# A gated two-layer kernel on eight cores: the row of biases by distance is made earlier, in another PSUM bank; gates and the fp8 weight's parameters come later in the order

## The chip, the cores and the metric

The kernel runs on the eight cores of one Trainium2 chip. Each core computes one of eight sequences, with no exchange between cores. The metric is the device time in microseconds (us) of the slowest core. The median of three runs before the change is 69.82 us (69.77 to 69.92). Differences of under 0.2% (0.14 us) can't be told from no change by this measurement.

## The reference, cut to what matters

Per core there are 256 tokens of width 128 and a context of the same size. Four blocks follow each other, each gated and added to the stream:

```
x = x + tanh(g_xattn[0]) * causal_attention(layernorm(x), ctx, ctx)              # 16 heads of 8
x = x + tanh(g_ffn[0])   * fp8_linear(layernorm(x), weight, weight_scale, bias)
x = x + tanh(g_xattn[1]) * attention(layernorm(x) @ wq, ctx @ wk, ctx @ wv, bias_by_distance) @ wo
x = x + tanh(g_ffn[1])   * top2_of_8_experts(layernorm(x), wg, w1, w3)
```

The bias of the third block depends only on the head and on the distance between query and key: 32 buckets of distance, a table `rel_bias` of 32 x 16. The kernel multiplies the exponentials of the scores by `exp(bias)`, so it needs `exp(rel_bias)` spread over all distances and then over the [128 x 384] tiles of each head.

## The kernel before, in words

Attention is done per half `c` of the tokens (128 queries) and per unit `u` of heads. Layer 0's first half works with four heads per unit (4 units), all other halves with two heads per unit (8 units). An item is named by kind, layer, half and unit, as `F.0.1.3`. For one unit the items are: `F` (TensorE, scores of the first pass, 128x512 in a bank of PSUM family S), `M` (VectorE, row maxima of F), `T` (TensorE, turns the maxima), `B` (ScalarE or VectorE, copies T into the tile qB), `G` (TensorE, scores of the second pass, with the maxima taken off, into a bank of family E), `E` (ScalarE, exponential of G), `W` (GpSimd or VectorE, causal mask in layer 0, product with the bias tile `ebias` in layer 1), `V` (TensorE, product with the values), `OC`, `OT`, `AT` (copy, turn and normalise the heads). Ahead of them queries and keys are split in bf16 pieces and turned: `kT` and `qT` on TensorE, copied by `kc` (ScalarE or VectorE, into kS) and `qc` (into qA). Between the layers come `x1`, its statistics `x1s`, the quantising `xd` and `fp8`, `qzT`, `ff`, `x2`, `x2T`, `x2c`, `q1p` (the new queries), `pow` (the power that gives the scale) and `qhi` (the first piece of the new queries, which begins layer 1).

The order of all this is written by hand: `TOKENS` is one list of items, and each engine does its own items of that list in that order. An item waits with semaphores for its inputs. So an item that waits holds up everything behind it on its engine. `@act`, `@dve`, `@pool` move an item from its home engine to another; `+n` puts n blank matmuls ahead of it.

PSUM banks are handed out in rotation along the same list: families S (2 banks), E (2), C (3), O (1). A TensorE item first waits (`take`) until the item that had its bank before has been read by its consumer.

The items that the change touches:

- `tab` (ScalarE) holds exp(rel_bias), 32 x 16. `distp` (TensorE, L1114) multiplies it with a one-hot matrix of buckets by distance (`onehot`, loaded by DMA) into 16 x 512 in PSUM. `dist` (ScalarE, L427) copies that to SBUF. SyncE then writes it to DRAM (`bias_by_distance`) and reads it back in eight loads of 384 KB, one for each pair of heads, into `ebias` (L381).
- `gates` (ScalarE, L438) takes tanh of the four gates, which two small loads (`g_x`, `g_f`) put on all partitions.
- `consts` (GpSimd, L549 to L551) makes three parameters of the fp8 block from the gates, the bias b8 and the scale of w8 (the semaphore ldw8 counts the loads of w8, of its scale and of b8).

SyncE issues all loads but the context from one list: x, blanks for layer 0's keys, rel, ctxt, wk, wv, onehot, w8, g_x, g_f, the scale of w8, b8, wq, wo, wg, four blanks for layer 1's keys, w1, w3. Only then does it wait for `dist`, write the row and load the eight tables.

The waits of the three items:

```
elif kind == "distp":
    pe.wait_ge(*done("tab"))
    pe.wait_ge(sems["ldonehot"], TOTAL["ldonehot"])
    take(item, done("dist"))
...
if kind == "gates":
    act.wait_ge(sems["ldgates"], TOTAL["ldgates"])
...
elif kind == "consts":
    pool.wait_ge(*done("gates"))
    pool.wait_ge(sems["ldw8"], TOTAL["ldw8"])
```

Of the kernel before, what the change touches and what calls it, by code (L numbers as in the profile page):

```python
# [55 lines left out]
V.0.0.1 M.0.1.3 F.0.1.5 T.0.1.1 k1hi k1rest.0@pool k1mid.0@act M.0.1.4 B.0.1.0@dve G.0.1.1 OC.0.0.0 OT.0.0.0 G.0.1.0
F.0.1.7 B.0.1.1 E.0.1.1 AT.0.0.1.0 k1rest.1@pool G.0.1.3 E.0.1.0 dec.0 AT.0.0.1.1 M.0.1.5 T.0.1.2 F.0.1.6 G.0.1.2
distp AT.0.0.0.0 AT.0.0.0.1 dec.1 E.0.1.3 B.0.1.2 G.0.1.5 x1.0 E.0.1.2 dist E.0.1.5 dec.2 x1s.0.0 M.0.1.7 k1low.0@pool
kT.1.0.0 kc.1.0.0.0 x1s.0.1 M.0.1.6 T.0.1.3 W.0.1.0 G.0.1.4 kc.1.0.0.1 E.0.1.4 W.0.1.1 V.0.1.0 W.0.1.3 xd.0.0@pool wqp
wqc W.0.1.2 xd.0.1 xd.0.2 V.0.1.1 OC.0.1.0 xd.0.3 fp8.0.0 B.0.1.3@dve G.0.1.7 E.0.1.7 fp8.0.1 fp8.0.2 dec.3 fp8.0.3  # L60
dec.4 fp8.0.4 dec.5 x1b.0@dve qzT.0 G.0.1.6 dec.6 E.0.1.6 qzc.0@dve x1s.0.2@pool pow.1.0 xsw.0 W.0.1.5 W.0.1.4 ff.0+3
x2.0 x2s.0.0 OT.0.1.0 W.0.1.7 W.0.1.6 V.0.1.2 x2T.0 x2s.0.1 x2s.0.2 k1mid.1@act V.0.1.3 x2c.0 q1p.0 pow.2.0 AT.0.1.0.0
AT.0.1.0.1 OC.0.1.1 qhi.1.0@act qrest.1.0 OT.0.1.1+2 qdup.1.0 k1low.1@pool kT.1.1.0 AT.0.1.1.0 AT.0.1.1.1 x1.1 x1s.1.0
x1s.1.1 xd.1.0 xd.1.1 xd.1.2 qmid.1.0@act qlow.1.0@pool qT.1.0.0+11 xd.1.3 fp8.1.0 x1s.1.2@pool pow.1.1 kc.1.1.0.0
fp8.1.1 qT.1.0.1 kc.1.1.0.1 qc.1.0.0@act kT.1.0.1 kc.1.0.1.1 F.1.0.3+5 kc.1.0.1.0 qc.1.0.1@act fp8.1.2 M.1.0.3
kT.1.1.1 fp8.1.3@pool fp8.1.4@pool kc.1.1.1.0 F.1.0.2 F.1.0.1 kc.1.1.1.1 M.1.0.2 xsw.1 qzT.1+2 F.1.0.0 T.1.0.1 M.1.0.1
qzc.1 M.1.0.0 B.1.0.1 ff.1+2 F.1.0.7 G.1.0.2 E.1.0.2 x1b.1 F.1.0.5 x2.1 x2s.1.0 x2T.1+1 x2s.1.1 x2c.1 T.1.0.0 B.1.0.0
woT x2s.1.2 pow.2.1 woTg q1p.1 qhi.1.1@act M.1.0.7 qdup.1.1 v1p v1c G.1.0.0 F.1.0.4 E.1.0.0 M.1.0.5 G.1.0.3 E.1.0.3
qrest.1.1 qmid.1.1 qlow.1.1 W.1.0.2 F.1.0.6 qT.1.1.0 qc.1.1.0@act wogp wogc M.1.0.4 T.1.0.2+1 B.1.0.2 M.1.0.6 G.1.0.1
W.1.0.0 E.1.0.1 W.1.0.3@dve F.1.1.0+2 T.1.0.3 M.1.1.0 B.1.0.3 F.1.1.1 G.1.0.4 G.1.0.5 F.1.1.2 qT.1.1.1 E.1.0.4 E.1.0.5  # L70
qc.1.1.1@act G.1.0.6 M.1.1.1 T.1.1.0 W.1.0.1 F.1.1.3 V.1.0.0 M.1.1.2 E.1.0.6 B.1.1.0@dve G.1.1.0 F.1.1.7 G.1.0.7
E.1.1.0 W.1.0.4 M.1.1.3 M.1.1.7 F.1.1.6 E.1.0.7 V.1.0.1 T.1.1.1 G.1.1.1 M.1.1.6 W.1.0.7@dve F.1.1.5 W.1.0.5 T.1.1.3
OC.1.0.0 V.1.0.2 W.1.0.6 OT.1.0.0 V.1.0.3 B.1.1.1@dve G.1.1.2 F.1.1.4 B.1.1.3@dve AT.1.0.0.0 E.1.1.1 W.1.1.1 OC.1.0.1
W.1.1.0 E.1.1.2 M.1.1.5 G.1.1.3 E.1.1.3 OT.1.0.1 AT.1.0.0.1 G.1.1.6 M.1.1.4 AT.1.0.1.0 AT.1.0.1.1 E.1.1.6 T.1.1.2
G.1.1.7 aT.0 aTc.0 V.1.1.0 x3T.0 B.1.1.2@dve wog x3p.0 W.1.1.6@dve E.1.1.7 G.1.1.4 W.1.1.2 G.1.1.5 E.1.1.5 x3c.0@dve
h1.0.0 W.1.1.3 V.1.1.1 h1.0.1 x3.0 x3s.0.0 E.1.1.4 OC.1.1.0 x3s.0.1 x3s.0.2@pool W.1.1.5@dve pow.3.0 W.1.1.4@dve
V.1.1.2 th.0.0 W.1.1.7 V.1.1.3 lg.0 th.0.1 OC.1.1.1 si.0.0 OT.1.1.0 si.0.1 OT.1.1.1 lgs.0.0 AT.1.1.0.0 rank.0.1
AT.1.1.0.1 h3.0.0 AT.1.1.1.0 AT.1.1.1.1 aT.1 aTc.1 x3T.1+4 rank.0.0 ev.0.0 rs3.0.0 x3p.1 lgs.0.1 rank.0.2 h3.0.1
rank.0.3 x3c.1 lg.1 x3.1 h1.1.0 x3s.1.0 nmr.0 ge.0 gk.0 x3s.1.1 gsum.0.0 x3s.1.2 gsum.0.1 ev.0.1 gm.0.0@act rs3.0.1
h1.1.1 rs3.0.2 pow.3.1 th.1.0 rs3.1.0 lgs.1.0 lgs.1.1 nmr.1 ge.1 rank.1.0 rank.1.1 rank.1.2 rank.1.3 gsum.0.2 th.1.1  # L80
# [1192 lines left out]
```

## Time and profile before

| | |
|---|---|
| median of three runs | 69.82 us (69.77 to 69.92) |
| the profiled execution | 69.89 us |
| span of its slowest core, core 7 | 68.2 us |
| spans of the eight cores | 66.3 to 68.2 us |
| TensorE busy | 58.7 us, 86% of the span |
| VectorE, ScalarE, GpSimd busy | 55.5, 48.6, 39.9 us |
| granted TensorE clock | 1.00 in all 40 slices |

The span runs from the first to the last instruction of one core; the time of the execution is 1.69 us longer than the longest span (69.89 less 68.2). Rows of a timeline give start, duration, engine, line, operation, output and inputs, and in brackets the idle time of the engine ahead of it and what ended that. Matmul rows that follow each other overlap by their tails, so the distance from start to start is what a group takes from TensorE.

### The profile page before, as it was taken

The page shows a single profiled execution, that of the slowest core. Times are in us where ns is not written, and L with a number is a line of the kernel's source. Part 1 is how long each engine was busy: PE and PEld are TensorE (multiplying, and loading weights), DVE is VectorE, ACT ScalarE, POOL GpSimd, SP SyncE. Part 2 cuts the span into 40 slices and gives each one's busy share as a digit, 9 for nine tenths or more (in the row PEclk, how much of TensorE's full clock was granted, in tenths as well). Part 3 has the DMA queues.
Part 4 walks back from the last instruction along what each step waited for, and adds up shares of the span by engine and source line. Part 5 has one row for each costly group of instructions (what it writes and reads, how often), then busy time and mean ns, then how long its engine had stood idle before and what let it go on. Part 6 is the DMA issues. An engine that isn't in the chain of part 4 may idle for free.

```text
span 68.2 us, 2021 instructions; the slowest of 8 cores (66.3 to 68.2 us)
## 1 busy us (share of the span) xinstructions
PE 58.7 (86%) x648; PEld 39.0 (57%) x648; DVE 55.5 (81%) x169; ACT 48.6 (71%) x115; POOL 39.9 (59%) x82
## 2 busy tenths in 40 slices
PE   1997893799999999899588799999999999996750
PEld 0335661667485656679257587676684458441740
DVE  4869999279999897388999999796878697999970
ACT  0866953989589799598968999782956923697700
POOL 6979036637827836625524668999995702489100
PEclk9999999999999999999999999999999999999999
DMA  0677309989400002899999989500000000000002
GB/s 0 191 126 126 68 0 228 206 211 290 109 8 10 10 19 9 104 124 264 165 196 184 232 133 307 152 0 0 10 0 0 0 0 0 10 0 5 0 0 77
DMA packets 8442, 6.09 MB, mean 89 GB/s; under 512 B 1216, under 2 KB 8384, under 8 KB 8432
## 3 DMA queue, kind: packets, MB, share of 16 engines
q1 hardware_dynamic: 8144, 5.83, 41.7%
q10 hardware_dynamic: 288, 0.13, 0.7%
q8 instruction: 6, 0.10, 0.6%
q14 instruction: 4, 0.03, 0.1%
HBM read 5.01 MB, written 0.16 MB: 76 GB/s over the span
## 4 chain that ended last, share of the span: by engine, by line
PE 58%; DVE 29%; issue 7%; ACT 2%; DVEq 0%; ACTq 0%
PE pO L1070 12%; PE pE L1051 8%; DVE qx L803 7%; PE pC L1079 3%; PE pS L1028 3%; PE pC L1169 3%; PE pS L1018 3%; PE pS L1169 3%; PE pS L1026 3%; PE pC L1175 3%; DVE rq L737 2%; PE pC L1038 2%; DVE kS L874 2%; DVE probs L860 2%; PE pC L999 2%
## 5 line engine op out<-in xcount | busy, mean ns | idle before, releaser
L803 DVE TENSOR_REDUCE qx<-pS 128x2 bf16<-128x512 f32 (+1 forms) x28 | 18.5, 688 | 2.6 <-PE pS L1024 1.4
L622 POOL TENSOR_TENSOR probs<-probs,ebias 128x512 f32<-128x512 f32 x11 | 13.7, 1270 | 1.4 <-ACT probs L501 1.4
L501 ACT ACTIVATE probs<-pE 128x512 f32<-128x512 f32 x23 | 13.3, 600 | 1.2 <-PE pE L1051 1.0
L1051 PE MATMUL pE<-qB,kS 128*128 128x128 bf16 x96 | 9.1, 220 | 0.0
L1070 PE MATMUL pO<-probs,vals 128*9 128x128 f32 x224 | 8.7, 274 | 0.2 <-POOL probs L616 0.2
L616 POOL TENSOR_SCALAR_AFFINE_SELECT probs<-probs 128x256 f32<-128x256 f32 (+1 forms) x12 | 5.8, 495 | 5.2 <-ACT probs L501 5.1
L1051 PEld LDWEIGHTS pE<-qB,kS 128*128 128x128 bf16 x96 | 6.3, 98 | 2.4 <-ACT probs L501 1.3
L1028 PE MATMUL pS<-kS,qA 128*128 128x256 bf16 x32 | 6.1, 272 | 1.1 <-DVE qx L803 0.8
L1070 PEld LDWEIGHTS pO<-probs,vals 128*9 128x9 f32 x224 | 4.8, 89 | 3.6 <-issue 2.3
L427 ACT ACTIVATE kS<-pC 64x512 bf16<-64x512 bf16 x10 | 5.9, 587 | 0.2
L563 POOL TENSOR_TENSOR rs<-rs,minus_half 128x1 f32<-128x1 f32 x6 | 3.5, 579 | 2.8 <-DVE rs L719 2.5
L427 ACT ACTIVATE o<-pO 128x256 f32<-128x256 f32 x7 | 2.7, 385 | 3.1 <-PE pO L1070 3.1
L1191 PE MATMUL pO<-blank 128*128 128x512 bf16 x8 | 3.6, 631 | 1.4 <-POOL blank L510 1.4
L1038 PE MATMUL pC<-idb,qx 128*128 128x128 bf16 x32 | 4.4, 219 | 0.0
L973 PE MATMUL pC<-blank 128*128 128x256 bf16 x26 | 4.2, 273 | 0.1
L427 ACT ACTIVATE qB<-pC 128x256 bf16<-128x256 bf16 x9 | 3.5, 387 | 0.4 <-PE pC L1038 0.2
L999 PE MATMUL pC<-idb,qx 128*128 128x128 bf16 x24 | 2.1, 218 | 1.9 <-issue 1.5
L907 DVE TENSOR_TENSOR probs<-pE,ebias 128x512 f32<-128x512 f32 x5 | 3.3, 684 | 0.4 <-ACT pE L501 0.4
L501 ACT ACTIVATE pE<-pE 128x512 f32<-128x512 f32 x5 | 2.8, 588 | 0.8 <-PE pE L1051 0.8
L1028 PEld LDWEIGHTS pS<-kS,qA 128*128 128x128 bf16 x32 | 2.3, 97 | 1.9 <-DVE qx L803 1.6
L1079 PE MATMUL pC<-idf,o 128*128 128x128 f32 x16 | 3.3, 290 | 0.0
L610 POOL TENSOR_TENSOR qx<-rq,qx 128x128 bf16<-128x128 f32 x2 | 0.9, 427 | 4.2 <-ACT qx L427 4.2
(204 smaller groups left out, 148.7 us busy)
## 6 DMA issues: line engine op xcount, KB each, us to landing
ebias<-bias_by_distance SPq DMA_DIRECT2D x8, 384.0 KB, 12.3
w_s<-w SPq DMA_DIRECT2D x2, 512.0 KB, 6.7
kS<-blank SPq DMA_DIRECT2D x4, 128.0 KB, 3.4
kS<-blank SPq DMA_DIRECT2D x1, 256.0 KB, 3.5
ctxn<-ctx_n ACTq DMA_DIRECT2D x2, 64.0 KB, 2.3
x_s<-x SPq DMA_DIRECT2D x2, 64.0 KB, 2.1
ctxt<-ctx_t SPq DMA_DIRECT2D x1, 128.0 KB, 4.2
out<-y SPq DMA_DIRECT2D x2, 64.0 KB, 1.6
```

What stands on the lines that cost most here:

```text
L427: nc.scalar.activation(dst, src, ACT.Copy, scale=scale).then_inc(sems[counter(kind, *at_)], 1)
L501: nc.scalar.activation(dst, bank("G", *at_)[:, :], ACT.Exp, scale=1.0 if layer else SCALE).then_inc(sems[counter(*item)], 1)
L616: signal(pool.affine_select(out=pu, in_=pu, compare_op=ALU.is_ge, fill=0.0, base=0, pattern=[[0, HG if c == 0 else 2], [1, P]], channel_mu ...
L622: signal(pool.tensor_tensor(probs[1, c][:, u], probs[1, c][:, u], bias_of(c, u), ALU.mult), *item)
L803: signal(v.tensor_reduce(dst, bank("F", layer, c, u)[:, :].rearrange("p (n k) -> p n k", n=len(hs)), AX.X, ALU.max, negate=True), "M", lay ...
L973: mm(bank(*item)[:, 0:S], blank[:, 0:P], blank[:, 0:S], start=True, stop=True)
L1028: last = mm(dst[:, j * S:(j + 1) * S], q[:, u, :], k[:, h, :], start=True, stop=True)
L1038: last = tr(dst[:, a * P:(a + 1) * P], stack_of(qx[layer], c * H + HG * g + 2 * a), idb[:, :])
L1051: last = mm(dst[:, (2 * j + kb) * P:(2 * j + kb + 1) * P], k[:, h, tokens(kb)], q[:, u, :], start=True, stop=True)
L1070: last = mm(psum["O", 0][32 * j:32 * j + DH + 1, g * P:(g + 1) * P], vals[layer][:, kb, HG * g + j, :], src, start=(kb == 0), stop=(kb == ...
L1079: last = tr(dst[:, a * P:(a + 1) * P], o[layer][:, c, hf, a * P:(a + 1) * P], idf[:, :])
L1169: signal(mm(bank(*item)[:, :], x3T[:, tokens(c)], w1_s[:, 4 * t:4 * t + 4, :].rearrange("p e d -> p (e d)"), start=True, stop=True), *item)
```

## The change

`distp` and its copy `dist` move forward in the list. `distp` is now done right after `F.0.0.3`, ahead of `kT.0.1.0`, and takes a bank of family E (the second pass) in place of one of family C. `dist` comes after `qc.0.1.0`, ahead of `B.0.0.3`. `gates` goes from its place after `qc.0.0.0`, `qmid.0.1` and the other early pieces to a place between `E.0.0.0` and `E.0.0.1`. `consts` goes from its place ahead of `W.0.0.2` to one after `k1rest.1`, ahead of `k1low.0` and `W.0.1.0`. No operation is added or removed. SyncE's list is the same as before: w1 and w3 already stood ahead of the table's write and loads, and still do.

```
-qlow.0.1@pool F.0.0.3 M.0.0.3 fc kT.0.1.0 kc.0.1.0.1@dve gates T.0.0.2 kc.0.1.1.1 kc.0.1.0.0 F.0.0.0 qT.0.1.0 M.0.0.0
+qlow.0.1@pool F.0.0.3 M.0.0.3 distp fc kT.0.1.0 kc.0.1.0.1@dve T.0.0.2 kc.0.1.1.1 kc.0.1.0.0 F.0.0.0 qT.0.1.0 M.0.0.0
...
-OTHER_BANK = {("kT", 0, 0, 0): "E", ("kT", 0, 0, 1): "E", ("qT", 0, 0, 0): "S", ("qT", 0, 0, 1): "S", ("k1p",): "O",
+OTHER_BANK = {("distp",): "E", ("kT", 0, 0, 0): "E", ("kT", 0, 0, 1): "E", ("qT", 0, 0, 0): "S", ("qT", 0, 0, 1): "S", ("k1p",): "O",
```

On TensorE, at the place where it goes to (L1024 above is `F.0.0.3`, L989 `kT.0.1.0`, L1038 `T.0.0.2`):

```order
 L1015 MATMUL pS<-causal,idb 128x512
 L1024 MATMUL pS<-kS,qA 128x128 x4
+L1114 MATMUL pE<-onehot_s,tab 16x512
 L989 MATMUL pC<-idb,kx 128x128 x4
 L1038 MATMUL pC<-idb,qx 128x128 x2
```

`distp` now stands ahead of the keys' second turn and of everything behind it. On TensorE, at the place that it leaves (the two L1051 are `G.0.1.2` and `G.0.1.5`, L989 is `kT.1.0.0`, the L1038 behind it `T.0.1.3`):

```order
 L1018 MATMUL pS<-causal,idb 128x2x128
 L1026 MATMUL pS<-kS,qA 128x256 x2
-L1051 MATMUL pE<-qB,kS 128x128 x4
-L1114 MATMUL pC<-onehot_s,tab 16x512
-L1051 MATMUL pE<-qB,kS 128x128 x4
+L1051 MATMUL pE<-qB,kS 128x128 x8
 L989 MATMUL pC<-idb,kx 128x128 x4
 L1038 MATMUL pC<-idb,qx 128x128 x2
```

The two second passes now follow each other directly. On ScalarE, in the first half of layer 0 (tg is `gates`; kS x2 are `kc.0.1.1.1` and `kc.0.1.0.0`; the qB are `B.0.0.2` and `B.0.0.3`; qA is `qc.0.1.0`; probs is `E.0.0.2`):

```order
 L427 ACTIVATE tab<-pC 32x16
 L427 ACTIVATE qx<-rq 128x16x2x8
-L438 ACTIVATE tg<-g_s 128x4
 L427 ACTIVATE kS<-pC 64x4x128 x2
 L427 ACTIVATE qB<-pC 128x256
 L427 ACTIVATE qA<-pC 128x512
+L427 ACTIVATE dist<-pE 16x512
 L427 ACTIVATE qB<-pC 128x256
 L501 ACTIVATE probs<-pE 128x512
```

The gates have left the place ahead of the key copies, and the copy of the row has come in behind the query copy. On GpSimd (L549 to L551 are `consts`, L616 x4 are the masks `W.0.0.2`, `.3`, `.0`, `.1`, L601 x2 are `k1rest`, L605 is `k1low.0`):

```order
 L541 TENSOR_SCALAR center<-idf 128x128
 L578 COPY vals<-ctxn 128x16x8
+L616 AFFINE_SELECT probs<-probs 128x512 x4
+L601 TENSOR_TENSOR rk<-k1f,kx 128x128 x2
 L549 TENSOR_SCALAR b8g<-b_s,tg 128x128
 L550 TENSOR_SCALAR half<-tg 128x1
 L551 TENSOR_SCALAR wsc<-w8s_s,tg 128x1
-L616 AFFINE_SELECT probs<-probs 128x512 x4
-L601 TENSOR_TENSOR rk<-k1f,kx 128x128 x2
 L605 TENSOR_TENSOR kx<-rk,kx 128x16x8
```

The three parameters now stand behind the four masks and the two key remainders. VectorE's and SyncE's rows are the same as before.

## Rows read from the trace of the kernel before

**Rows 1.** The page: shares of the chain that ended last, by engine.

```profile
PE 58%; DVE 29%; issue 7%; ACT 2%; DVEq 0%; ACTq 0%
```

**Rows 2.** Spans and granted clock of four of the eight cores.

```profile
core 0: 67.8 us, clock 1.000
core 1: 66.6 us, clock 1.000
...
core 5: 66.3 us, clock 0.999
...
core 7: 68.2 us, clock 1.000
```

**Rows 3.** Timeline of ScalarE on core 7: gates, key copies, the row's copy.

```profile
11.36 0.21 ACT L438 ACTIVATE tg<-g_s 128x4 f32<-128x4 f32 x1 [1.85 <-DMA g_s<-g_f]
11.59 1.21 ACT L427 ACTIVATE kS<-pC 64x512 bf16<-64x512 bf16 x2
...
22.68 0.59 ACT L427 ACTIVATE dist<-pC 16x512 f32<-16x512 f32 x1 [0.36 <-PE pC L1114]
```

**Rows 4.** Timeline of TensorE on core 7, qT.0.1.0.

```profile
12.28 0.38 PE L999 MATMUL pC<-idb,qx 128*128 128x128 bf16 x4 [1.47 <-issue]
```

**Rows 5.** Timeline of GpSimd on core 0, then of its TensorE.

```profile
13.32 0.62 POOL L549 TENSOR_SCALAR b8g<-b_s,tg 128x128 f32<-128x128 f32 x1 [2.05 <-DMA b_s<-b]
...
14.35 0.27 POOL L551 TENSOR_SCALAR wsc<-w8s_s,tg 128x1 f32<-128x1 f32 x1
...
15.35 0.41 PE L1070 MATMUL pO<-probs,vals 128*9 128x128 f32 x8 [0.53 <-POOL probs L616]
```

**Rows 6.** Timeline of ScalarE on core 5, four places.

```profile
9.39 0.19 ACT L438 ACTIVATE tg<-g_s 128x4 f32<-128x4 f32 x1
...
11.66 0.38 ACT L427 ACTIVATE qB<-pC 128x256 bf16<-128x256 bf16 x1
...
20.84 0.59 ACT L427 ACTIVATE dist<-pC 16x512 f32<-16x512 f32 x1 [0.36 <-PE pC L1114]
...
26.86 0.37 ACT L427 ACTIVATE qx<-pC,rs 128x128 bf16<-128x128 f32 x1
```

**Rows 7.** Timeline of TensorE on core 5: kT.0.1.0, G.0.0.3, distp, G.0.1.5, qzT.0, V.0.1.3, q1p.0.

```profile
9.59 0.39 PE L989 MATMUL pC<-idb,kx 128*128 128x128 bf16 x4
...
12.49 0.39 PE L1048 MATMUL pE<-qB,kS 128*128 128x128 bf16 x4
...
19.78 1.03 PE L1114 MATMUL pC<-onehot_s,tab 32*16 32x512 f32 x2
20.74 0.40 PE L1051 MATMUL pE<-qB,kS 128*128 128x128 bf16 x4
...
23.44 0.22 PE L1121 MATMUL pC<-idb,qz 128*128 128x128 bf16 x1
...
25.77 0.63 PE L1070 MATMUL pO<-probs,vals 128*9 128x128 f32 x16 [0.24 <-POOL probs L616]
26.33 0.49 PE L1135 MATMUL pC<-wqc,x2T 128*128 128x128 f32 x2
```

**Rows 8.** Timeline of VectorE on core 5: the quantised x, and x2.0.

```profile
23.02 0.28 DVE L790 TENSOR_TENSOR qz<-yq,mg 128x128 bf16<-128x128 f32 x1
...
24.59 0.35 DVE L946 SCALAR_TENSOR_TENSOR x<-pC,xsw,x1b 128x128 f32<-128x128 f32 x1 [0.42 <-PE pC L1126]
```

**Rows 9.** Timeline of GpSimd on core 5: the mask W.0.1.0 and behind it, and pow.2.0.

```profile
19.02 1.19 POOL L616 TENSOR_SCALAR_AFFINE_SELECT probs<-probs 128x256 f32<-128x256 f32 x3 [1.75 <-ACT probs L501]
...
25.76 0.55 POOL L563 TENSOR_TENSOR rs<-rs,minus_half 128x1 f32<-128x1 f32 x1 [0.24 <-DVE rs L719]
```

**Rows 10.** Timeline of SyncE on core 7: the issue of g_f's load.

```profile
6.57 0.43 SPq L381 DMA_DIRECT2D g_s<-g_f  x1
```

**Rows 11.** Core 1: the issue of the one-hot load, and its landing (size, us to landing).

```profile
5.10 0.43 SPq L381 DMA_DIRECT2D onehot_s<-onehot  x1
...
onehot_s<-onehot SPq DMA_DIRECT2D x1, 64.0 KB, 4.0
```

More of the change, by code:

```diff
@@ L51 @@
 qhi.0.1 k0mid.1 k0low.1 qrest.0.1 qc.0.0.0@act M.0.0.2 fv qdup.0.1 tabtr tab kT.0.1.1 kc.0.1.1.0@dve qmid.0.1@act
-qlow.0.1@pool F.0.0.3 M.0.0.3 fc kT.0.1.0 kc.0.1.0.1@dve gates T.0.0.2 kc.0.1.1.1 kc.0.1.0.0 F.0.0.0 qT.0.1.0 M.0.0.0
-F.0.0.1 M.0.0.1 T.0.0.3 B.0.0.2 G.0.0.2 qT.0.1.1 qc.0.1.0@act F.0.1.1 M.0.1.1 T.0.0.0 B.0.0.3 G.0.0.3 E.0.0.2 T.0.0.1
-B.0.0.0 B.0.0.1@dve v0.0@pool consts E.0.0.3 F.0.1.0 qc.0.1.1 k1c W.0.0.2 G.0.0.0 F.0.1.2 G.0.0.1 W.0.0.3 V.0.0.2
-V.0.0.3 v0.1 M.0.1.0 F.0.1.3 T.0.1.0 M.0.1.2 E.0.0.0 F.0.1.4 W.0.0.0 E.0.0.1 OC.0.0.1@dve V.0.0.0 OT.0.0.1 W.0.0.1
@@ L56 @@
[L56 to L80, printed above, removed]
@@ L81 @@
-rs3.1.1 gk.1 dg.1.0 dg.1.1 h3.1.0 si.1.0 ev.1.0 si.1.1 h3.1.1 ev.1.1 gm.0.1 s1.0 s2.0@dve gsum.1.0 rs3.1.2 s3.0@dve
-gsum.1.1 gsum.1.2 acc.1.0 acc.1.1 y.0 y.1
+qlow.0.1@pool F.0.0.3 M.0.0.3 distp fc kT.0.1.0 kc.0.1.0.1@dve T.0.0.2 kc.0.1.1.1 kc.0.1.0.0 F.0.0.0 qT.0.1.0 M.0.0.0
+F.0.0.1 M.0.0.1 T.0.0.3 B.0.0.2 G.0.0.2 qT.0.1.1 qc.0.1.0@act dist F.0.1.1 M.0.1.1 T.0.0.0 B.0.0.3 G.0.0.3 E.0.0.2
+T.0.0.1 B.0.0.0 B.0.0.1@dve v0.0@pool E.0.0.3 F.0.1.0 qc.0.1.1 k1c W.0.0.2 G.0.0.0 F.0.1.2 G.0.0.1 W.0.0.3 V.0.0.2
@@ new lines @@
+V.0.0.3 v0.1 M.0.1.0 F.0.1.3 T.0.1.0 M.0.1.2 E.0.0.0 gates F.0.1.4 W.0.0.0 E.0.0.1 OC.0.0.1@dve V.0.0.0 OT.0.0.1
+W.0.0.1 V.0.0.1 M.0.1.3 F.0.1.5 T.0.1.1 k1hi k1rest.0@pool k1mid.0@act M.0.1.4 B.0.1.0@dve G.0.1.1 OC.0.0.0 OT.0.0.0
+G.0.1.0 F.0.1.7 B.0.1.1 E.0.1.1 AT.0.0.1.0 k1rest.1@pool consts G.0.1.3 E.0.1.0 dec.0 AT.0.0.1.1 M.0.1.5 T.0.1.2
+F.0.1.6 G.0.1.2 AT.0.0.0.0 AT.0.0.0.1 dec.1 E.0.1.3 B.0.1.2 G.0.1.5 x1.0 E.0.1.2 E.0.1.5 dec.2 x1s.0.0 M.0.1.7
+k1low.0@pool kT.1.0.0 kc.1.0.0.0 x1s.0.1 M.0.1.6 T.0.1.3 W.0.1.0 G.0.1.4 kc.1.0.0.1 E.0.1.4 W.0.1.1 V.0.1.0 W.0.1.3
@@ new lines @@
+xd.0.0@pool wqp wqc W.0.1.2 xd.0.1 xd.0.2 V.0.1.1 OC.0.1.0 xd.0.3 fp8.0.0 B.0.1.3@dve G.0.1.7 E.0.1.7 fp8.0.1 fp8.0.2
+dec.3 fp8.0.3 dec.4 fp8.0.4 dec.5 x1b.0@dve qzT.0 G.0.1.6 dec.6 E.0.1.6 qzc.0@dve x1s.0.2@pool pow.1.0 xsw.0 W.0.1.5
+W.0.1.4 ff.0+3 x2.0 x2s.0.0 OT.0.1.0 W.0.1.7 W.0.1.6 V.0.1.2 x2T.0 x2s.0.1 x2s.0.2 k1mid.1@act V.0.1.3 x2c.0 q1p.0
+pow.2.0 AT.0.1.0.0 AT.0.1.0.1 OC.0.1.1 qhi.1.0@act qrest.1.0 OT.0.1.1+2 qdup.1.0 k1low.1@pool kT.1.1.0 AT.0.1.1.0
+AT.0.1.1.1 x1.1 x1s.1.0 x1s.1.1 xd.1.0 xd.1.1 xd.1.2 qmid.1.0@act qlow.1.0@pool qT.1.0.0+11 xd.1.3 fp8.1.0
@@ new lines @@
+x1s.1.2@pool pow.1.1 kc.1.1.0.0 fp8.1.1 qT.1.0.1 kc.1.1.0.1 qc.1.0.0@act kT.1.0.1 kc.1.0.1.1 F.1.0.3+5 kc.1.0.1.0
+qc.1.0.1@act fp8.1.2 M.1.0.3 kT.1.1.1 fp8.1.3@pool fp8.1.4@pool kc.1.1.1.0 F.1.0.2 F.1.0.1 kc.1.1.1.1 M.1.0.2 xsw.1
+qzT.1+2 F.1.0.0 T.1.0.1 M.1.0.1 qzc.1 M.1.0.0 B.1.0.1 ff.1+2 F.1.0.7 G.1.0.2 E.1.0.2 x1b.1 F.1.0.5 x2.1 x2s.1.0
+x2T.1+1 x2s.1.1 x2c.1 T.1.0.0 B.1.0.0 woT x2s.1.2 pow.2.1 woTg q1p.1 qhi.1.1@act M.1.0.7 qdup.1.1 v1p v1c G.1.0.0
+F.1.0.4 E.1.0.0 M.1.0.5 G.1.0.3 E.1.0.3 qrest.1.1 qmid.1.1 qlow.1.1 W.1.0.2 F.1.0.6 qT.1.1.0 qc.1.1.0@act wogp wogc
@@ new lines @@
+M.1.0.4 T.1.0.2+1 B.1.0.2 M.1.0.6 G.1.0.1 W.1.0.0 E.1.0.1 W.1.0.3@dve F.1.1.0+2 T.1.0.3 M.1.1.0 B.1.0.3 F.1.1.1
+G.1.0.4 G.1.0.5 F.1.1.2 qT.1.1.1 E.1.0.4 E.1.0.5 qc.1.1.1@act G.1.0.6 M.1.1.1 T.1.1.0 W.1.0.1 F.1.1.3 V.1.0.0 M.1.1.2
+E.1.0.6 B.1.1.0@dve G.1.1.0 F.1.1.7 G.1.0.7 E.1.1.0 W.1.0.4 M.1.1.3 M.1.1.7 F.1.1.6 E.1.0.7 V.1.0.1 T.1.1.1 G.1.1.1
+M.1.1.6 W.1.0.7@dve F.1.1.5 W.1.0.5 T.1.1.3 OC.1.0.0 V.1.0.2 W.1.0.6 OT.1.0.0 V.1.0.3 B.1.1.1@dve G.1.1.2 F.1.1.4
+B.1.1.3@dve AT.1.0.0.0 E.1.1.1 W.1.1.1 OC.1.0.1 W.1.1.0 E.1.1.2 M.1.1.5 G.1.1.3 E.1.1.3 OT.1.0.1 AT.1.0.0.1 G.1.1.6
@@ new lines @@
+M.1.1.4 AT.1.0.1.0 AT.1.0.1.1 E.1.1.6 T.1.1.2 G.1.1.7 aT.0 aTc.0 V.1.1.0 x3T.0 B.1.1.2@dve wog x3p.0 W.1.1.6@dve
+E.1.1.7 G.1.1.4 W.1.1.2 G.1.1.5 E.1.1.5 x3c.0@dve h1.0.0 W.1.1.3 V.1.1.1 h1.0.1 x3.0 x3s.0.0 E.1.1.4 OC.1.1.0 x3s.0.1
+x3s.0.2@pool W.1.1.5@dve pow.3.0 W.1.1.4@dve V.1.1.2 th.0.0 W.1.1.7 V.1.1.3 lg.0 th.0.1 OC.1.1.1 si.0.0 OT.1.1.0
+si.0.1 OT.1.1.1 lgs.0.0 AT.1.1.0.0 rank.0.1 AT.1.1.0.1 h3.0.0 AT.1.1.1.0 AT.1.1.1.1 aT.1 aTc.1 x3T.1+4 rank.0.0 ev.0.0
+rs3.0.0 x3p.1 lgs.0.1 rank.0.2 h3.0.1 rank.0.3 x3c.1 lg.1 x3.1 h1.1.0 x3s.1.0 nmr.0 ge.0 gk.0 x3s.1.1 gsum.0.0 x3s.1.2
@@ L83 @@
+gsum.0.1 ev.0.1 gm.0.0@act rs3.0.1 h1.1.1 rs3.0.2 pow.3.1 th.1.0 rs3.1.0 lgs.1.0 lgs.1.1 nmr.1 ge.1 rank.1.0 rank.1.1
+rank.1.2 rank.1.3 gsum.0.2 th.1.1 rs3.1.1 gk.1 dg.1.0 dg.1.1 h3.1.0 si.1.0 ev.1.0 si.1.1 h3.1.1 ev.1.1 gm.0.1 s1.0
+s2.0@dve gsum.1.0 rs3.1.2 s3.0@dve gsum.1.1 gsum.1.2 acc.1.0 acc.1.1 y.0 y.1
 """.split()
```

## The prediction

> **What bounds the kernel now.** I read the chain of work that ended last first, then the spans of all cores, then each core's timeline of one engine at a time. The chain lies on TensorE for 58% and on VectorE for 29% [rows 1], so a stall on another engine costs something only if one of these two waits for it. The granted clock is full all the way, so no term below is one of the clock.
>
> The spans are the telling view. All cores do the same work, yet they take from 66.3 to 68.2 us [rows 2]; the four that are not shown lie between. The reader is to see where they part. The row's copy `dist` starts at 22.68 on core 7 [rows 3] and at 20.84 on core 5 [rows 6], 1.84 apart. From there to the end core 7 takes 45.5 us (68.2 less 22.68) and core 5 takes 45.5 too (66.3 less 20.84). So the whole spread arises before `dist`, in the first 21 us, and the rest runs alike on every core. The metric is the slowest core's time: it is set by what disturbs a core early.
>
> Two disturbances show. On core 7 ScalarE stands still for 1.85 us until the load of g_f lands, and only then does `gates`; behind it in the order are the key copies, from 11.59 [rows 3]. TensorE's `qT.0.1.0` takes a bank that these copies empty. It comes at 12.28, after 1.47 us of idling [rows 4]. The profile writes "issue" there, since it does not name the semaphore; the order of the list does. Core 5 does `gates` at 9.39 without any wait [rows 6]. On core 0 the wait is another one: GpSimd waits 2.05 us for b8's load before `consts`, which ends at 14.62, and the masks W stand behind it. TensorE then waits for a mask, 0.53 us in the row shown [rows 5]. Both kinds of wait are for small loads whose landing differs from core to core.
>
> **The change, part by part.** *Gates later.* It is one instruction of 0.2 us [rows 3, 6]. Behind `E.0.0.0`, that is after 14 us, g_f has landed even on core 7, at 11.36. So the 1.85 us wait goes. It leaves 0.21 us on ScalarE at the new place, among exponentials; this I count with ScalarE's lateness below. The first user of the gates is `x1.0`, on all cores more than 3 us later.
>
> *Consts later.* Three operations, from 13.32 to 14.62 on core 0, 1.3 us [rows 5]. At the new place, ahead of `W.0.1.0`, GpSimd idles 1.75 us before that mask in the undisturbed core [rows 9]: 1.3 fit in, with 0.45 to spare. If GpSimd came there 0.45 us later than I think, each further tenth would land on `W.0.1.0`. The load of b8, at 13.3 at the latest here, is long in by then. First users are `x1b.0` and `xsw.0`, well behind.
>
> With both waits gone the disturbed cores should run like the undisturbed ones. Two of them, cores 5 and 1, took 66.3 and 66.6 [rows 2]. I take the slowest of them, 66.6, since the slowest core counts: 68.2 less 1.6.
>
> A rule of the Trainium skill speaks against this term: DMA: Bandwidth & Descriptors, section "Anatomy of one DMA — SWDGE (gpsimd) path", gives one load a constant 2.0 us and its bytes over 436 GB/s. That fit is for loads of the other path than these. By it g_f, issued at 6.57 [rows 10], would be in at 8.6, before ScalarE comes to it, the moved gates would give nothing, and the sum would be 68.2 and not 66.6. By the row the load took 4.8 us and ScalarE idled 1.85 [rows 3]; the row decides.
>
> *distp earlier.* What matters is whether an undisturbed core gains or loses, so I walk core 5. `distp` takes 0.96 us of TensorE, from 19.78 to the next start at 20.74 [rows 7]. In front of `kT.0.1.0` it moves that from 9.59 to 10.55 [rows 7], with its last result at 10.94. ScalarE's second key copy waits for it. Then come, one after the other, that copy (0.60, half of 1.21), B.0.0.2 (0.38), qc.0.1.0 (0.59, taken like dist, of the same width), the moved `dist` (0.59) and B.0.0.3. This is 2.16 us, less some 0.1 at each hand-over, where rows overlap: B.0.0.3 at about 12.85 where it was 11.66 [rows 3, 6]. It ends at 13.23, so G.0.0.3 starts at 13.25 instead of 12.49 [rows 7]: 0.76 late. The lower bound of this lateness is some 0.3: about that much of the 0.96 is eaten by gaps that TensorE had between `kT.0.1.0` and the next groups. The upper is 0.96. I take 0.6 by the time the values of layer 0's first half are done, near the 0.76 row, less what the masks gain, which no longer have `consts` ahead of them.
>
> *distp gone from its old place.* TensorE is 0.96 us shorter there, and ScalarE 0.59. But on core 5 VectorE is nearly as late as TensorE behind it: it ends the quantised x at 23.30, and `qzT.0`, which needs that, starts at 23.44 [rows 7, 8]. VectorE's list is not shortened and comes 0.6 late, so `x2.0` goes from 24.59 to 25.2 and ends at 25.5 [rows 8]. What TensorE gets back shows only behind that: V.0.1.2 is then already done, and x2T.0 (0.3) and V.0.1.3 (0.56, from 25.77 to 26.33) follow [rows 7], so `q1p.0` starts at about 26.4, where it was 26.33. `pow.2.0` was done at 26.31 [rows 9]; with the 0.6 it is done at 26.9. So `qhi.1.0`, the start of layer 1, goes from 26.86 [rows 6] to 26.9: 0.05 late. Cost and gain nearly cancel on an undisturbed core.
>
> *The bank.* G.0.0.3 now takes the bank that `dist` empties, but `dist` stands ahead of B.0.0.3 on ScalarE anyway, so this adds nothing. `kT.1.0.0` and `wqp` wait on earlier banks than before: nothing either.
>
> *The tables* can be issued once `dist` is there, at 13 instead of 23 us, behind w1 and w3. No wait in the trace is ended by a table, with the row made at 22.68 [rows 3]. Earlier tables hide nothing that showed: zero. Their 3 MB pass earlier; no load that is needed between 13 and 30 us stands behind them.
>
> **The sum.** Span 68.2 - 1.6 + 0.05 = 66.65. The profiled execution took 69.89, that is 1.69 more than its span; 66.65 + 1.69 = 68.34. The median of the runs is 0.07 under the profiled one. I say 68.25 us, 2.2% below 69.82.
>
> **The rivals.** *Better than that.* If early lateness is only the 0.3, or TensorE hides it, while the 0.96 comes back in full as far as `pow.2.0` allows (26.31), layer 1 starts 0.55 earlier: 66.6 - 0.55 + 1.62 = 67.7, at best 67.4 if also the slowest core comes out like core 5 (0.3 less). For it: the cores' early gaps. Against it: VectorE has next to none between 13 and 24 us. Chance 0.18.
>
> *The early cost is not recovered.* If ScalarE's and VectorE's 0.76 stay to the end, 66.6 + 0.76 + 1.62 = 69.0. For it: VectorE's list is saturated there. Against it: the slack in front of `q1p.0`. Chance 0.13.
>
> *Slower: the one-hot load takes the role of g_f.* `distp` waits for it, and TensorE has all behind it. On core 1 it is issued at 5.10 and lands 4.0 later, at 9.1 [rows 11]; `distp` comes at 9.6. The margin is 0.5 us. Each us later is a us on the path. It decides from a landing 1.6 us behind 9.6, at 11.2, that is a load of 6.1 us; at 11.6 the time would be 70.2. For it: b8's load was in only at 13.3 on core 0 [rows 5]. It stands five places behind the one-hot load, at 0.49 each (5.10 to 6.57 are three places, [rows 10, 11]), so it was issued at 7.5 and took 5.8. Against it: the 4.0 of core 1 is the longest of the eight cores. Chance 0.07.
>
> *The change doesn't do what it says*: the waits of rows 3 to 5 are not worth their length, since something else holds the slowest core, or w8's late landing now stops another engine. Then only the 0.05 is left, 69.8 to 69.9. This is also where the page's constant would put it. Against it: the idle rows and the equal 45.5 us. Chance 0.05.
>
> The forecast, 68.0 to 68.7, has 0.57.
>
> **How the numbers follow.** The range leaves out the slower rivals (0.12) and little of the better one: 67.4 to 69.0. No change can be told from within 0.2% (0.14 us). Faster: 0.57 + 0.18 + 0.13 and part of the no-effect case, 0.89; same 0.04; slower 0.07.
>
> **What the changed profile would show.** Right: the spread of the spans falls from 1.9 to under 0.8; ScalarE goes on with the key copies without a wait for g_f; no GpSimd wait for b8; `distp` at about 9.6 on TensorE; B.0.0.3 about a microsecond later than on core 5 before; `dist` near 12.4; from `qhi.1.0` to the end as long as before, and `qhi.1.0` at 26.9 to 27.2 on the slowest core. Wrong: an idle row of TensorE ended by the one-hot load; a wait of VectorE for `W` or `consts`; a start of layer 1 before 26.4 (cost over-counted) or after 27.5 (cost not recovered).

## The result: 0.6% faster, where 2.2% was forecast

The changed kernel takes 69.40 us in the median of five runs, beside 69.84 us for the kernel before. The ratio is 0.9939 (95% interval 0.9914 to 0.9963), so it is faster, but by little more than a quarter of what I forecast, and the time lies outside my range of 67.4 to 69.0. The profiled execution took 69.42 us. Executions more than 1.5% longer than the fastest of their kernel count in the medians and not in the ratios: here 71.48 us and, for the kernel before, 71.17, and in experiment d 69.87 and 70.04.

The page of the changed kernel (the chain's shares by engine), and its list of cores with span and granted clock:

```profile
PE 50%; DVE 26%; DMA 6%; issue 5%; SPq 5%; POOL 3%; ACT 3%; DVEq 0%
...
core 0: 67.2 us, clock 0.994
...
core 3: 67.1 us, clock 1.000
core 4: 67.1 us, clock 1.000
...
core 6: 67.6 us, clock 0.998
core 7: 67.4 us, clock 0.993
```

Beside [rows 2] two things show. The spread of the spans has shrunk from 1.9 to 0.5 us, as forecast. But the whole group now lies at 67.1 and above, where the undisturbed core 5 had 66.3. The slowest core has gained 0.6 us and the fastest has lost 0.8.

The chain now has DMA and SyncE's queue in it, 6% and 5% of the span. This is the load of wk on core 6, the slowest: TensorE waits 0.49 us for it, and the core starts layer 1 at 27.88, 0.28 us behind core 7. TensorE and ScalarE on core 6:

```profile
8.02 0.68 PE L1084 MATMUL pO<-wk_s,ctxt 128*128 128x128 f32 x4 [0.49 <-DMA wk_s<-wk]
...
27.88 0.37 ACT L427 ACTIVATE qx<-pC,rs 128x128 bf16<-128x128 f32 x1
```

ScalarE of the changed kernel on core 7, in order of time; the rows answer to [rows 3, 6]:

```profile
9.52 0.59 ACT L427 ACTIVATE kS<-pC 64x512 bf16<-64x512 bf16 x1
11.08 0.59 ACT L427 ACTIVATE kS<-pC 64x512 bf16<-64x512 bf16 x1 [0.97 <-PE pC L989]
...
12.35 0.57 ACT L427 ACTIVATE dist<-pE 16x512 f32<-16x512 f32 x1
12.83 0.36 ACT L427 ACTIVATE qB<-pC 128x256 bf16<-128x256 bf16 x1
...
15.27 0.23 ACT L438 ACTIVATE tg<-g_s 128x4 f32<-128x4 f32 x1
...
27.60 0.37 ACT L427 ACTIVATE qx<-pC,rs 128x128 bf16<-128x128 f32 x1
```

The wait for g_f is gone: the first key copy starts at 9.52. The gates run at 15.27 without a wait. The second key copy waits 0.97 us for `kT.0.1.0`, which now stands behind `distp`. B.0.0.3 starts at 12.83. Layer 1 (`qhi.1.0`) starts at 27.60, where core 5 had it at 26.86 before.

TensorE of the changed kernel on core 7; the rows answer to [rows 7]:

```profile
9.69 1.03 PE L1114 MATMUL pE<-onehot_s,tab 32*16 32x512 f32 x2
10.65 0.40 PE L989 MATMUL pC<-idb,kx 128*128 128x128 bf16 x4
...
13.37 0.39 PE L1048 MATMUL pE<-qB,kS 128*128 128x128 bf16 x4
...
15.25 0.62 PE L1070 MATMUL pO<-probs,vals 128*9 128x128 f32 x16
...
24.51 0.22 PE L1121 MATMUL pC<-idb,qz 128*128 128x128 bf16 x1 [0.47 <-DVE qz L790]
...
25.71 0.62 PE L1070 MATMUL pO<-probs,vals 128*9 128x128 f32 x16
26.27 0.33 PE L1130 MATMUL pC<-idf,x 128*128 128x128 f32 x1
26.52 0.62 PE L1070 MATMUL pO<-probs,vals 128*9 128x128 f32 x16
27.08 0.49 PE L1135 MATMUL pC<-wqc,x2T 128*128 128x128 f32 x2
```

G.0.0.3 comes at 13.37 (12.49 before). TensorE now idles 0.47 us for the quantised x ahead of `qzT.0`, where it was just in time before. The time saved at the row's old place has turned into this wait and shorter ones ahead of it (0.19 and 0.21 us at 20.8 and 21.6). Behind it V.0.1.2 (25.71) still stands ahead of `x2T.0` (26.27). On core 5 before, V.0.1.2 and `x2T.0` stood so:

```profile
24.65 0.62 PE L1070 MATMUL pO<-probs,vals 128*9 128x128 f32 x16
25.20 0.33 PE L1130 MATMUL pC<-idf,x 128*128 128x128 f32 x1
```

Both come 1.06 to 1.07 us later now. V.0.1.3 comes only 0.75 later (26.52, where it was 25.77): before it waited 0.24 us for its mask [rows 7], and this wait is gone. Layer 1 starts 1.08 us behind V.0.1.3 now, and 1.09 us behind it before.

### The profile page after: what moved, and what is told of

Its sections match the earlier page's. It is cut to its first block, busy times and chain, and to the rows that moved or that the text cites. A ratio compares the mean times of both kernels' runs of the same rounds, so it can differ in the third digit from the quotient of the medians.

```text
span 67.6 us, 2022 instructions; the slowest of 8 cores (67.1 to 67.6 us)
## 1 busy us (share of the span) xinstructions
PE 58.8 (87%) x648; PEld 39.2 (58%) x648; DVE 55.5 (82%) x169; ACT 48.6 (72%) x115; POOL 39.9 (59%) x82
## 4 chain that ended last, share of the span: by engine, by line
PE 50%; DVE 26%; DMA 6%; issue 5%; SPq 5%; POOL 3%; ACT 3%; DVEq 0%
PE pO L1070 10%; DVE qx L803 8%; DMA wk_s<-wk 6%; SPq L381 5%; PE pE L1051 4%; PE pC L1169 3%; PE pC L1079 3%; PE pS L1169 3%; PE pC L1175 3%; PE pS L1018 2%; PE pS L1026 2%; DVE probs L860 2%; PE pC L1038 2%; PE pS L1028 2%; POOL probs L616 2%
## 5 line engine op out<-in xcount | busy, mean ns | idle before, releaser
L1051 PE MATMUL pE<-qB,kS 128*128 128x128 bf16 x96 | 9.1, 220 | 0.2 <-ACT qB L427 0.2
L616 POOL TENSOR_SCALAR_AFFINE_SELECT probs<-probs 128x256 f32<-128x256 f32 (+1 forms) x12 | 5.9, 500 | 4.9 <-ACT probs L501 4.8
L1051 PEld LDWEIGHTS pE<-qB,kS 128*128 128x128 bf16 x96 | 6.2, 97 | 1.8 <-ACT probs L501 1.0
L1038 PE MATMUL pC<-idb,qx 128*128 128x128 bf16 x32 | 4.4, 219 | 0.2 <-DVE qx L803 0.2
L1038 PEld LDWEIGHTS pC<-idb,qx 128*128 128x128 bf16 x32 | 2.6, 97 | 1.0 <-issue 0.6
```

What stands on the lines that cost most here:

```text
L616: signal(pool.affine_select(out=pu, in_=pu, compare_op=ALU.is_ge, fill=0.0, base=0, pattern=[[0, HG if c == 0 else 2], [1, P]], channel_mu ...
L1038: last = tr(dst[:, a * P:(a + 1) * P], stack_of(qx[layer], c * H + HG * g + 2 * a), idb[:, :])
L1051: last = mm(dst[:, (2 * j + kb) * P:(2 * j + kb + 1) * P], k[:, h, tokens(kb)], q[:, u, :], start=True, stop=True)
```

## The experiments

Times are medians. "Start of layer 1" is the start of `qhi.1.0` on ScalarE. Ratios are to the kernel before, run on the same chip (69.75 us beside a to d, 69.78 beside h, i and j, 69.76 beside e and f).

**Gates and consts alone (a).** The row of biases stays where it was. The edit, in the list of the kernel before:

```
-... kc.0.1.0.1@dve gates T.0.0.2 ...     +... kc.0.1.0.1@dve T.0.0.2 ...
-... E.0.0.0 F.0.1.4 ...                  +... E.0.0.0 gates F.0.1.4 ...
-... v0.0@pool consts E.0.0.3 ...         +... v0.0@pool E.0.0.3 ...
-... k1rest.1@pool G.0.1.3 ...            +... k1rest.1@pool consts G.0.1.3 ...
```

> Gates and consts at their later places, the row of biases where it was before. Theory one (the early row matmul and its copy make every core 0.75 us later, the moved gates and consts cost nothing): spans of 66.2 to 66.7 us, start of layer 1 (qhi.1.0) at 26.8 to 27.2 on all cores, time 68.2 us, ratio 0.977 to the kernel before. Rival (the lateness of the changed kernel comes from gates among the exponentials and from consts ahead of the mask W.0.1.0): spans of 67.1 to 67.5 as in the changed kernel, time 69.3 us.

Measured: 68.27 us (68.10 to 68.32), ratio 0.9782 (0.9758 to 0.9807). This beats both kernels. All spans lie between 66.2 and 66.6 us. So the 2.2% that I had forecast for the whole change is what these two moves bring without the early row, and this kernel is the one to keep. Two of its cores, and on core 4 ScalarE at the start of layer 1:

```profile
core 3: 66.2 us, clock 1.000
core 4: 66.3 us, clock 1.000
...
26.81 0.37 ACT L427 ACTIVATE qx<-pC,rs 128x128 bf16<-128x128 f32 x1
```

Its GpSimd on core 4, where the masks W.0.1.x follow consts:

```profile
16.70 0.63 POOL L549 TENSOR_SCALAR b8g<-b_s,tg 128x128 f32<-128x128 f32 x1
19.02 1.20 POOL L616 TENSOR_SCALAR_AFFINE_SELECT probs<-probs 128x256 f32<-128x256 f32 x3 [0.63 <-ACT probs L501]
```

The mask starts at 19.02, as on core 5 before [rows 9]; the idle time ahead of it is 0.63 in place of 1.75. So consts are hidden there, and the moved gates cost nothing either: layer 1 starts at 26.81, where core 5 had 26.86. Theory one's numbers came, and the rival (67.1 and more) fell.

**The row alone (b).** `distp` and `dist` early and in family E, gates and consts as before:

```
-... M.0.0.3 fc ... qc.0.1.0@act F.0.1.1 ... G.0.1.2 distp AT.0.0.0.0 ... E.0.1.2 dist E.0.1.5
+... M.0.0.3 distp fc ... qc.0.1.0@act dist F.0.1.1 ... G.0.1.2 AT.0.0.0.0 ... E.0.1.2 E.0.1.5
```

> The row of biases early and in the other bank, gates and consts where they were. Theory one: a core whose small loads land in time comes out at 67.1 us (66.3 + 0.75), one with a late g_f or b8 at up to 68.4 (the early row hides only a part of such a wait), time 69.8 to 70.2 us. Rival: spans of 66.3 to 68.2 as before, time 69.8 us or less, and the lowest span stays at 66.3.

Measured: 69.94 us (69.52 to 71.52), ratio 1.0020 (0.9994 to 1.0047). Four cores have 67.1 or 67.2, those with late loads 67.6 to 68.0. Two cores of it, then ScalarE on core 5:

```profile
core 5: 68.0 us, clock 1.000
core 6: 67.2 us, clock 0.997
...
11.14 0.21 ACT L437 ACTIVATE tg<-g_s 128x4 f32<-128x4 f32 x1 [1.62 <-DMA g_s<-g_f]
```

The undisturbed cores pay 0.8 us for the early row without any other edit. A g_f wait of 1.62 us adds another 0.8 to 0.9 to its core, since part of it now lies beside `distp`. The lateness belongs to the row.

**Gates alone (c).**

```
-... kc.0.1.0.1@dve gates T.0.0.2 ...     +... kc.0.1.0.1@dve T.0.0.2 ...
-... E.0.0.0 F.0.1.4 ...                  +... E.0.0.0 gates F.0.1.4 ...
```

> Only the gates later. Theory one: no ScalarE wait for g_f; cores whose b8 load lands after 12 us still wait in consts on GpSimd and come out at 67.4 to 67.8, the others at 66.3 to 66.6; time 69.2 to 69.5 us. Rival (the g_f wait alone sets the slowest core): 68.3 us. If the gates among the exponentials cost: no core under 66.5.

Measured: 72.76 us, ratio 1.0425 (1.0396 to 1.0455). No theory had this. GpSimd and TensorE on core 4, and the busy times, granted clock and DMA from 16 to 20 us:

```profile
14.72 0.63 POOL L549 TENSOR_SCALAR b8g<-b_s,tg 128x128 f32<-128x128 f32 x1 [3.47 <-ACT tg L438]
...
16.75 1.20 PE L1070 MATMUL pO<-probs,vals 128*9 128x128 f32 x16 [2.31 <-POOL probs L616]
...
16.00:20.00 4.00, 3.21 (x32) 1.38 (x32) 1.52 (x3) 0.42 (x1) 3.58 (x8) 0.61 0.58 144
```

What I missed stands in the code that I had shown: consts wait for the gates. With gates behind E.0.0.0 and consts still ahead of W.0.0.2, GpSimd stands 3.47 us, the masks stand behind consts, and V.0.0.2 waits 2.31 us for a mask. After that idling the granted clock is 0.61 on average over these 4 us, between the levels of 2.4 GHz and 1.2 GHz; the sixteen value products take 1.20 us where the changed kernel has 0.62. So the two moves of the change are one: gates can only go later if consts go too, as the 3.0 us that c loses to the kernel before (72.76 against 69.75) show.

**Consts alone (d).** The other two lines of edit a.

> Only consts later. Theory one: the cores with a late b8 come down to 66.3 to 66.7, a core with a late g_f stays at 67.5 to 68.2; time 69.2 to 69.8 us. Rival (consts ahead of W.0.1.0 costs): all cores at least 0.3 us longer than 66.3.

Measured: 69.31 us (68.62 to 70.04) in the median of four runs, where the kernel before has 69.75. The ratio of 0.9848 (0.9809 to 0.9886), from 68.62 and 68.75 alone, leaves out the very wait that the gates still have. In the profiled execution, of 69.87 us, ScalarE waits more than 1 us for g_f on three cores:

```profile
core 3: 68.2 us, clock 0.995
core 6: 66.3 us, clock 1.000
...
11.35 0.20 ACT L438 ACTIVATE tg<-g_s 128x4 f32<-128x4 f32 x1 [1.81 <-DMA g_s<-g_f]
```

The row of the gates is of core 3. Core 6 waits for nothing and has 66.3, so consts at their new place cost nothing. In this execution the landing of g_f makes the slowest core. In 68.62 and 68.75 no core took more than 67.0 us. That g_f landed in time there is likely, but no trace shows it.

**Which part of the early row costs: the copy (h).** The changed kernel, with the copy cut to 8 columns. GpSimd fills the other columns with ones at about 7 us (0.51 us, in `fv`), so the biases are not the reference's, and SyncE waits for that too. The same fill is in i and j.

```
-dist=lambda: (dist[:, :], bank(made)[0:H, :])
+dist=lambda: (dist[:, 0:8], bank(made)[0:H, 0:8])
```

> The changed kernel with ScalarE's copy of the early row cut from 512 to 8 columns (the rest of the row is filled with ones by GpSimd ahead of it, so the biases are not the reference's); the row's matmul stays whole. If ScalarE's 0.5 us at the early place is a part of the lateness: B.0.0.3 at 12.4 us in place of 12.83, start of layer 1 at 27.2 to 27.3 in place of 27.6, time 69.05 us. Rival (TensorE's 0.96 us alone sets it): start of layer 1 at 27.5 to 27.6, time 69.35 us.

Measured: 69.35 us (ratio 0.9935, 0.9913 to 0.9958), beside 69.36 for the changed kernel run again on the same chip. ScalarE on core 4 (copy, B.0.0.3, start of layer 1) and TensorE's first values:

```profile
12.31 0.15 ACT L428 ACTIVATE dist<-pE 16x8 f32<-16x8 f32 x1
12.37 0.38 ACT L428 ACTIVATE qB<-pC 128x256 bf16<-128x256 bf16 x1
...
27.57 0.37 ACT L428 ACTIVATE qx<-pC,rs 128x128 bf16<-128x128 f32 x1
...
15.22 0.62 PE L1072 MATMUL pO<-probs,vals 128*9 128x128 f32 x16
```

B.0.0.3 moved forward by 0.4 us, as expected, and nothing behind it did. On core 4 of the changed kernel the values start at 15.21 and layer 1 at 27.57, and G.0.0.3, which needs B.0.0.3, starts at 13.33 in both. The rival was right. ScalarE's lateness, on which I had built the early cost, lies off the path.

**The copy and the matmul (i).** As h, and with the matmul cut too:

```
-mm(bank(*item)[0:H, :], tab[:, :], onehot_s[:, :], start=True, stop=True)
+mm(bank(*item)[0:H, 0:8], tab[:, :], onehot_s[:, 0:8], start=True, stop=True)
```

> The changed kernel with the early matmul and the copy both cut to 8 columns (the rest of the row is ones, so the biases are not the reference's). What is left is the order without its cost at either place. Theory one (an early cost of 1.05 us, of which some 0.3 comes back where the row was made before): B.0.0.3 at 11.7, start of layer 1 at 26.5 us, spans of 65.9 to 66.2, time 67.8 us. Rival (all of the 0.96 us comes back at the old place): start of layer 1 at 25.9, time 67.2 us.

Measured: 68.65 us (ratio 0.9841, 0.9811 to 0.9871). TensorE's first values and the start of layer 1 on core 4:

```profile
14.54 0.62 PE L1072 MATMUL pO<-probs,vals 128*9 128x128 f32 x16
...
26.90 0.37 ACT L428 ACTIVATE qx<-pC,rs 128x128 bf16<-128x128 f32 x1
```

Against h `kT.0.1.0` comes 0.79 us earlier (9.82, it was 10.61), the values 0.68 and layer 1 0.67. So TensorE's time at the early place goes through nearly one to one. But both of my numbers for this run, 67.8 and 67.2, were too low: layer 1 starts at 26.90 and not at 26.5. With neither cost the row's absence at its old place gives nothing.

One piece of the early lateness is left in i. `qT.0.1.0` starts at 10.69, as in a, but F.0.1.1 starts at 12.22 where a has 12.05, and the values come 0.17 late (14.54, in a 14.37). The changed kernel has this step as well: on core 7 `qT.0.1.0` is 0.74 late (11.43, on core 5 before 10.69) and F.0.1.1 0.88 (12.93, before 12.05). No row names what F.0.1.1 waits for; the cause stays open.

**The row small at its old place (j).** Kernel a with the two cuts of i and the fill.

> Gates and consts later, the row's matmul and copy at their place of before but both cut to 8 columns (the biases are not the reference's). Against the kernel with the whole row at that place (68.27 us) this is what the row costs there. Theory one: VectorE carries the path there, so only 0.3 us: start of layer 1 at 26.5 to 26.6 in place of 26.8, time 67.95 us. Rival: 0.9 us, start of layer 1 at 25.9, time 67.4 us.

Measured: 68.55 us (ratio 0.9831, 0.9801 to 0.9861), beside 0.9782 for a on another chip. There is no gain; the median is even 0.28 us above that of a, which the profiled spans don't show (66.3 to 66.5, in a 66.2 to 66.6). On core 4 layer 1 starts at 26.80 (26.81 in a). The start of `qzT.0` there, and VectorE's `fold` with the GpSimd mask beside it:

```profile
23.70 0.22 PE L1123 MATMUL pC<-idb,qz 128*128 128x128 bf16 x1 [0.31 <-DVE qz L792]
...
22.93 0.42 DVE L762 TENSOR_SCALAR fold<-mag 128x128 f32<-128x128 f32 x1
...
22.81 0.47 POOL L618 TENSOR_SCALAR_AFFINE_SELECT probs<-probs 128x256 f32<-128x256 f32 x1 [0.21 <-ACT probs L502]
```

The same rows in a, core 4:

```profile
23.44 0.22 PE L1121 MATMUL pC<-idb,qz 128*128 128x128 bf16 x1
...
22.89 0.21 DVE L760 TENSOR_SCALAR fold<-mag 128x128 f32<-128x128 f32 x1
...
23.64 0.53 POOL L616 TENSOR_SCALAR_AFFINE_SELECT probs<-probs 128x256 f32<-128x256 f32 x1 [1.09 <-ACT probs L501]
```

This is where the expected gain went. Without the row at its old place TensorE and ScalarE run ahead and then wait for VectorE (0.31 us ahead of `qzT.0`), whose own work starts no earlier. A mask on GpSimd moves forward by 0.8 us and now falls beside `fold` on VectorE, which takes 0.42 us in place of 0.21, and `qzT.0` comes 0.26 later. Behind it these 0.26 us come back: V.0.1.3, which waits 0.19 us for its mask in a, waits no longer and starts at 25.72 (25.73 in a). The row at its old place costs nothing that can be measured.

**The copy on VectorE (e).**

```
-... M.0.0.3 distp fc ... qc.0.1.0@act dist F.0.1.1
+... M.0.0.3 distp dist@dve fc ... qc.0.1.0@act F.0.1.1
```

> The changed kernel with the copy of the early row on VectorE, behind M.0.0.3, where VectorE idles 0.39 us until kT.0.1.0 is done, in place of ScalarE. If ScalarE's copy is a part of the lateness: B.0.0.3 at 12.4, start of layer 1 at 27.3 in place of 27.6, time 69.1 us. Rival (VectorE is full, so its list gets longer by what does not fit into the gap, 0.2 us or more): start of layer 1 at 27.7 or later, time 69.4 to 69.6 us.

Measured: 69.38 us (ratio 0.9949, 0.9920 to 0.9979), the same as the changed kernel. On core 4 `distp` starts at 9.88 and the first values at 15.47, 5.59 us later; in the changed kernel it is 5.56 (9.69 to 15.25). The copy takes 0.68 us of VectorE without a trace on the path. The time is the rival's, 69.4, and so is the start of layer 1 on core 4, 27.83; but `distp` itself starts 0.19 us late there, so a longer list of VectorE is not needed to explain it. That the copy doesn't matter on either engine agrees with h.

**V.0.1.2 ahead of qzT.0 (f).** The changed kernel with one item moved:

```
-... x1b.0@dve qzT.0 ... W.0.1.6 V.0.1.2 x2T.0
+... x1b.0@dve V.0.1.2 qzT.0 ... W.0.1.6 x2T.0
```

> The changed kernel with V.0.1.2 ahead of qzT.0 on TensorE, into the 0.47 us for which TensorE waits there for the quantised x, in place of behind ff.0, where the layer's end waits for it. If the order behind qzT.0 is why TensorE's saved 0.96 us did not come back: qzT.0 at 24.75 (0.25 later), x2T.0 at 25.95 in place of 26.27, start of layer 1 at 27.3 in place of 27.6, time 69.1 us. Rival (VectorE's statistics of x2 and the power on GpSimd set the start of layer 1, not TensorE): 27.8 or later, time 69.5 us.

Measured: 69.40 us (ratio 0.9955, 0.9933 to 0.9977). TensorE on core 0, where `distp` starts at 9.70:

```profile
24.36 0.62 PE L1070 MATMUL pO<-probs,vals 128*9 128x128 f32 x16 [0.30 <-ACT o L427]
24.91 0.23 PE L1121 MATMUL pC<-idb,qz 128*128 128x128 bf16 x1
...
26.40 0.30 PE L1130 MATMUL pC<-idf,x 128*128 128x128 f32 x1 [0.32 <-DVE x L946]
...
27.28 0.49 PE L1135 MATMUL pC<-wqc,x2T 128*128 128x128 f32 x2
```

V.0.1.2 doesn't fit into the hole: it waits for the copy that frees its bank and so delays `qzT.0` by 0.4 us. `x2T.0` then waits for x2.0 and comes 0.13 late, not 0.3 early; layer 1 starts at 27.81. My theory that the item's place is to blame fell in this form: the move only trades one wait for another. The rival's start came (27.8), but not its reason. `pow.2.0` ends at 27.64 in this run, and layer 1 again starts 1.08 us behind V.0.1.3 (26.73).

**The changed kernel again.**

> The changed kernel once more, beside these runs on the same chip. Start of layer 1 at 27.6 to 27.9, spans of 67.1 to 67.6, time 69.2 to 69.45 us, whatever the theory.

Measured: 69.36 us (ratio 0.9951, 0.9930 to 0.9972), spans of 67.1 to 67.5.

## Why the prediction was wrong

*What bounds the kernel: right.* The cores part only before `dist`, and for the 1.6 us of the sum through late landings of g_f and b8. Kernel a shows it alone: all spans within 0.4 us, the slowest 1.6 us under 68.2, which is the term of the sum to the tenth (66.6). The last 0.3 us between cores has other causes, one of them the load of wk in the changed kernel.

The constant of 2.0 us that the Trainium skill gives for a load of GpSimd's path, in DMA: Bandwidth & Descriptors, section "Anatomy of one DMA — SWDGE (gpsimd) path", would have made this term nothing. The loads here, issued by SyncE, don't follow it: g_f took 2.7 to 4.8 us on the eight cores before.

*Gates later, consts later: right in what they cost*, nothing, in a. I had not seen that consts wait for gates, so that the first move without the second costs 3.0 us (c). For the sum it did not matter, since both were moved.

*distp earlier: a term that was mis-sized, by the wrong path.* I put G.0.0.3 0.76 late and took 0.6 for the values. Measured between core 5 before and core 7 after: 0.88 for G.0.0.3 (13.37 less 12.49) and 0.88 for the values (15.25 less 14.37, the start on core 4 of a and on core 5 before). The number for B.0.0.3 was right (12.83, forecast 12.85), but it was the wrong path: h takes 0.4 us off it, and nothing follows. That 12.85 led to a G.0.0.3 only 0.12 us from the measured one was luck. The path is TensorE's own order: i takes 0.79 us off its early part, and the values follow by 0.68. Up to `qT.0.1.0` gaps ate some 0.2 of the 0.96 us, as I had thought, but that leaves some 0.75 late; my lower bound of 0.3 took what is eaten for what is left. The step at F.0.1.1 then adds 0.14 (see i). "Less what the masks gain" was wishful: on core 5 no value row waited for a mask there.

*distp gone from its old place: the step that failed.* I wrote that behind VectorE "V.0.1.2 is then already done". It stands behind `ff.0` in TensorE's list, and `ff.0` needs what VectorE makes, so it can't be done. I also did not see that an earlier mask slows VectorE's `fold`. The forecast had 0.55 come back of the 0.6. Measured: the quantised x is 1.06 late (24.08 against 23.02), `qhi.1.0` 0.74 (27.60 against 26.86). So 0.18 was added to the 0.88, where `fold` took 0.2 us longer, and 0.32 came back of TensorE's 0.96, with V.0.1.3's wait for its mask (0.24) gone. j says the same from the other side: the row at its old place costs nothing.

*The sum.* The lateness of layer 1 is 0.74 and not 0.05: 0.69 of the error, made of 0.28 (0.88 for 0.6), 0.18 (`fold`) and 0.23 (0.32 back, not 0.55). The slowest core, 6, took 67.6 us, where 66.6 and 0.74 give 67.34: another 0.26. The late wk is little of it, since the 66.6 was that of core 1 before, which itself started layer 1 0.22 us later than core 5:

```profile
27.08 0.37 ACT L427 ACTIVATE qx<-pC,rs 128x128 bf16<-128x128 f32 x1
```

Against this 27.08 core 6 is 0.80 late (27.88), and it takes 39.7 us from there to its end, where core 1 took 39.5. Last, the execution is 1.82 us longer than its span, not 1.69. Together this is 68.34 + 0.69 + 0.26 + 0.13 = 69.42, the profiled time.

The rival "the early cost is not recovered", with 69.0 and a chance of 0.13, was right in that the cost stays. Its 0.76 beside the measured 0.74 is in part luck, since it came from ScalarE's path and the 0.74 is 0.88 and 0.18 less 0.32. A start of layer 1 after 27.5 was my sign for this case, and it came. The one-hot load never came late (2.6 to 3.3 us on all cores), so the slower rival has nothing to show.

What stays open: from `qhi.1.0` to the end the changed kernel takes 39.5 to 39.8 us on its cores, before it was 39.4 to 39.5. No run tests whether the tables, which now pass from 20 to 22 us on, have a part in it. They are not needed for it: j, with the row at its old place, takes 39.6 to 39.7 on all cores.

## What to carry to other kernels

When the cores of one program differ in span, look for where they part before looking at what they all do: a wait for a small load that stands in an in-order queue ahead of urgent work is paid by the unluckiest core, and moving the waiting item behind that work, together with all that waits for it, was worth the whole wait here. An item that lies beside another engine's full list can cost nothing where it is, and nearly its whole length where it is moved in front of the path (0.88 of 0.96 us here); price both places by cutting the item small there. In a hand-written order, check for each item that is "already done" whether what stands ahead of it on its engine can be done.
